# Transposing P by DMA, and reordering the accumulator scaling, the end and the feed-forward entry, in a fused transformer layer

### What does this kernel compute?

```python
def reference(x, w_qkv, b_qkv, w_out, b_out, gate_w, gate_scale, up_w, up_scale, down_w, down_scale):
    # x (4, 2048, 2048) f32; 16 heads of 128; gate_w, up_w (8192, 2048), down_w (2048, 8192) int 0..255
    x = layernorm(x + attention(x, w_qkv, b_qkv, w_out, b_out))     # causal, scores / sqrt(128)
    Wg, Wu, Wd = [(w.astype(f32) - 128.0) * s[:, None] for w, s in
                  ((gate_w, gate_scale), (up_w, up_scale), (down_w, down_scale))]
    g = einsum('bsh,ih->bsi', x, Wg)
    u = einsum('bsh,ih->bsi', x, Wu)
    y = einsum('bsi,hi->bsh', silu(g) * u, Wd)
    return layernorm(x + y)                                         # (v - mean) / sqrt(var + 1e-5)
```

### What does the change do?

In attention the transposes of P leave TensorE: SyncE issues one DMA transpose per tile from `Pb` (three buffers) to `Pt` (three buffers), the copies from PSUM go, the scores get four PSUM banks in place of three, P V has two banks, and P V of tile n - 2 is issued after the scores and projections of iteration n. In round six VectorE scales each part of the accumulator by the down scale after adding to it, where POOL did so in the last round; POOL still issues the residual's DMAs. At the end POOL adds `ACC` to the product, VectorE takes block statistics (bn_stats, bn_aggr) in place of the sum and ScalarE's square, and ScalarE scales all tiles. At the entry of the feed-forward the transposes of the normalised tiles stand inside the output projection's second half, the last tile's stand right behind the first product M4, and VectorE prepares the operands XS6, XS3, XS1, XS7 whole, after the last copy.

```diff
         S32 = [reg(AWa, 8192 * i, 2048, F32) for i in range(2)]
-        Pb2 = [reg(AWa, 16384 + 4096 * i, 2048, BF16) for i in range(2)]
-        Pt = reg(AWa, 24576, 2048, BF16)
+        Pb = [reg(AWa, 16384, 2048, BF16), reg(AWa, 20480, 2048, BF16), XS4[:, 0:2048]]
+        Pt = [reg(AWa, 24576, 2048, BF16), reg(AWa, 28672, 2048, BF16), XS4[:, 2048:4096]]
         xt = [reg(AWa, 8192 * i, 2048, F32) for i in range(3)]
         xnb = [reg(AWa, 24576 + 4096 * i, 2048, BF16) for i in range(2)]
-        HB = reg(AWa, 16384, 8192, BF16)
-        G0, G1, G2, G3, U0, U1, U2, YJ = [reg(AWa, 2048 * i, 512, F32) for i in range(8)]
+        HB = reg(AWa, 0, 8192, BF16)
+        G0, G1, G2, G3, U0, U1, U2 = [reg(AWa, 16384 + 2048 * i, 512, F32) for i in range(7)]
+        ybst = reg(AWa, 30720, 192, F32)
...
+            for n in range(NH * NQT):
+                s = n % 3
+                L = 256 * (n % NQT + 1)
+                e.wait_ge(pn_ok, n + 1)
+                if n >= 3:
+                    e.wait_ge(av_mm, n - 2)
+                    e.wait_ge(pt_dma[s], 16 * (n // 3))
+                e.dma_start_transpose(Pt[s][:, 0:L].rearrange("p (k q) -> p k q", q=128),
+                                      Pb[s][:, 0:L]).then_inc(pt_dma[s], 16)
...
-            def scale_acc(k, lo, hi):
-
-                for c in range(lo, hi):
-                    t = 2 * k + c // 4
-                    acc = ACC[:, t * 2048 + (c % 4) * 512: t * 2048 + (c % 4) * 512 + 512]
-                    e.tensor_tensor(acc, acc, wide[:, (c % 4) * 512:(c % 4) * 512 + 512], OP.mult).then_inc(zm_ok, 1)
-
             def residual(t):
 
-                e.wait_ge(zm_ok, 4 * t + 4)
+                e.wait_ge(zm_ok, 25 + t)
...
-                if k >= 0:
-                    scale_acc(k, 0, 1)
                 hidden(pr, "C12", 0, 1, U2, G2)
-                if k >= 0:
-                    scale_acc(k, 1, 3)
                 hidden(pr, "C11", 0, 0, U1, G0)
-                if k >= 0:
-                    scale_acc(k, 3, 4)
-                    residual(2 * k)
                 hidden(pr, "C22", 1, 1, U0, G3)
-                if k >= 0:
-                    scale_acc(k, 4, 8)
-                    residual(2 * k + 1)
-            for t in range(4):
-                y = YB[t]
-                e.wait_ge(ynmr_ok, t + 1)
-                e.tensor_scalar(y, y, yrstd[:, t:t + 1], ynmr[:, t:t + 1], OP.mult, OP.add).then_inc(yn_p, 1)
+                if pr >= NPAIR - 4:
+                    residual(2 * (pr - (NPAIR - 4)))
+                    residual(2 * (pr - (NPAIR - 4)) + 1)
+            for n, (t, oc) in enumerate(down_groups(NROUND - 1)):
+                if n == 31:
+                    break
+                y = YB[t][:, oc * 512:(oc + 1) * 512]
+                if oc == 0:
+                    e.wait_ge(xr_dma[t], 16)
+                e.wait_ge(ym_ok, n + 1)
+                e.tensor_tensor(y, y, ACC[:, t * 2048 + oc * 512: t * 2048 + oc * 512 + 512],
+                                OP.add).then_inc(yadd_ok, 1)
...
-                    if j >= 4:
-                        e.wait_ge(pb_tr, 4 * h + j - 3)
-                        e.activation(Pt[:, 1024:256 * (j + 1)], PTb[:, 0:256 * (j - 3)],
-                                     AF.Identity).then_inc(ptb_cp, 1)
...
+                e.wait_ge(ymv_ok, t + 1)
+                e.activation(ystd[:, t:t + 1], mv[:, 2 * t + 1:2 * t + 2], AF.Sqrt, bias=c_eps[:]).then_inc(ystd_ok, 1)
                 e.wait_ge(ynmr_ok, t + 1)
-                e.activation(YB[t], YB[t], AF.Identity, scale=yrstd[:, t:t + 1],
+                lo = 1024 if t == NQT - 1 else 0
+                e.activation(YB[t][:, lo:2048], YB[t][:, lo:2048], AF.Identity, scale=yrstd[:, t:t + 1],
                              bias=ynmr[:, t:t + 1]).then_inc(yn_a, 1)
...
+                if n >= 3:
+                    e.wait_ge(pt_dma[n % 3], 16 * (n // 3))
+                e.tensor_scalar_mul(Pb[n % 3][:, 0:L], S32[s][:, 0:L], rvec[:, s:s + 1]).then_inc(pn_ok, 1)
...
+            def attended(g):
+
+                h = g // 2
+                e.wait_ge(av_mm, 4 * g + 4)
+                e.tensor_scalar_add(Oattn[:, g * 512:(g + 1) * 512], ps[4 + g % 2][:],
+                                    bqkv_s[:, 32 + h:33 + h]).then_inc(o_cp, 1)
+
+            for n in range(NH * NQT):
+                if n >= 7 and n % 4 == 3:
+                    attended((n - 7) // 4)
+                if n + 2 < NH * NQT:
+                    scores(n + 2)
+                if n + 1 < NH * NQT:
+                    recip(n + 1)
+                if n + 2 < NH * NQT:
+                    row_max(n + 2)
+                if n + 1 < NH * NQT:
+                    normalise(n + 1)
+            attended(2 * NH - 1)
...
+                if t == NQT - 1:
+                    break
                 e.wait_ge(xn_ok, t + 1)
                 if t >= 2:
                     e.wait_ge(tr_mm, 2 * (t - 1))
@@ -603,9 +585,8 @@
                 if pr:
                     e.wait_ge(h_ok, 4 * pr - 1)
                 else:
-                    e.wait_ge(xs_dma[0], 48)
-                    e.wait_ge(xs_dma[1], 48)
-                    e.wait_ge(xb_ok, NQT)
+                    e.wait_ge(xs_dma[2], 32)
+                    e.wait_ge(tr_mm, 2 * NQT - 2)
                 copy_bank(pr, "S4g", "M4g", G0, bank("A", "g"))
                 if pr:
                     e.wait_ge(h_ok, 4 * pr)
@@ -639,33 +620,13 @@
                     down_cast(4 * r + 2)
                     down_cast(4 * r + 3)
 
-            def square(t):
-
-                e.wait_ge(ymean_ok, t + 1)
-                if t:
-                    e.wait_ge(ystd_ok, t)
-                e.activation(YSQ, YB[t], AF.Square, bias=ymean[:, t:t + 1], accum_out=yvar[:, t:t + 1])
-                e.drain().then_inc(ysq_ok, 1)
-                e.wait_ge(ysq_ok, t + 1)
-                e.activation(ystd[:, t:t + 1], yvar[:, t:t + 1], AF.Sqrt,
-                             scale=1.0 / D, bias=c_eps[:]).then_inc(ystd_ok, 1)
-
-            def scale_y(t):
-
+            for t in range(NQT):
+                e.wait_ge(ymv_ok, t + 1)
+                e.activation(ystd[:, t:t + 1], mv[:, 2 * t + 1:2 * t + 2], AF.Sqrt, bias=c_eps[:]).then_inc(ystd_ok, 1)
                 e.wait_ge(ynmr_ok, t + 1)
-                e.activation(YB[t], YB[t], AF.Identity, scale=yrstd[:, t:t + 1],
+                lo = 1024 if t == NQT - 1 else 0
+                e.activation(YB[t][:, lo:2048], YB[t][:, lo:2048], AF.Identity, scale=yrstd[:, t:t + 1],
                              bias=ynmr[:, t:t + 1]).then_inc(yn_a, 1)
-
-            for t in range(NQT - 1):
-                square(t)
-                if t >= 5:
-                    scale_y(t - 1)
-            scale_y(NQT - 2)
-            e.wait_ge(mv_ok, NQT + 1)
-            e.activation(ystd[:, NQT - 1:NQT], mv[:, 1:2], AF.Sqrt, bias=c_eps[:]).then_inc(ystd_ok, 1)
-            e.wait_ge(ynmr_ok, NQT)
-            e.activation(YB[NQT - 1][:, 1024:2048], YB[NQT - 1][:, 1024:2048], AF.Identity,
-                         scale=yrstd[:, NQT - 1:NQT], bias=ynmr[:, NQT - 1:NQT]).then_inc(yn_a, 1)
 
 
         @block.vector
@@ -678,17 +639,19 @@
             def scores(n):
                 j = n % NQT
                 s = n % 2
+                if n >= 2:
+                    e.wait_ge(pn_ok, n - 1)
                 for kc in range(KC_OF[j]):
                     c = s_count(n // NQT, j, kc)
                     nn = min(512, 256 * (j + 1) - kc * 512)
                     dst = S32[s][:, kc * 512: kc * 512 + nn]
                     e.wait_ge(s_mm, c)
                     if kc + 1 < KC_OF[j]:
-                        e.tensor_scalar(dst, ps[(c - 1) % 3][:, 0:nn], 0.0, -3.0e38, OP.add, OP.max,
+                        e.tensor_scalar(dst, ps[(c - 1) % 4][:, 0:nn], 0.0, -3.0e38, OP.add, OP.max,
                                         accum_out=mx4[:, 4 * s + kc:4 * s + kc + 1]).then_inc(s_cp, 1)
                     else:
 
-                        e.tensor_tensor_reduce(dst, ps[(c - 1) % 3][:, 0:nn], mask_s[:, 512 - nn:512],
+                        e.tensor_tensor_reduce(dst, ps[(c - 1) % 4][:, 0:nn], mask_s[:, 512 - nn:512],
                                                1.0, -3.0e38, OP.add, OP.max,
                                                accum_out=mx4[:, 4 * s + kc:4 * s + kc + 1]).then_inc(s_cp, 1)
 
@@ -708,7 +671,9 @@
                 L = 256 * (n % NQT + 1)
                 s = n % 2
                 e.wait_ge(rv_ok, n + 1)
-                e.tensor_scalar_mul(Pb2[s][:, 0:L], S32[s][:, 0:L], rvec[:, s:s + 1]).then_inc(pn_ok, 1)
+                if n >= 3:
+                    e.wait_ge(pt_dma[n % 3], 16 * (n // 3))
+                e.tensor_scalar_mul(Pb[n % 3][:, 0:L], S32[s][:, 0:L], rvec[:, s:s + 1]).then_inc(pn_ok, 1)
 
             scores(0)
             row_max(0)
@@ -716,24 +681,25 @@
             recip(0)
             row_max(1)
             normalise(0)
-            for h in range(NH):
```

(252 more changed lines are left out.)

32 lines of the change are left out of this document (9 added, 23 removed).

### What does the profiler show before the change?

How to read it: one execution, slowest core, us unless ns; L and a number is a source line. 1 busy time by engine, 2 the same in 40 slices (tenths; PEclk the granted TensorE clock), 3 DMA queues, 4 the chain that set the end, 5 groups by cost and what they waited for, 6 DMA issues and landing times.

```text
span 2238.7 us, 35662 instructions; the slowest of 8 cores (2226.7 to 2238.7 us)
## 1 busy us (share of the span) xinstructions
PE 2109.6 (94%) x12512; PEld 1128.6 (50%) x12512; DVE 1369.5 (61%) x2295; ACT 850.6 (38%) x1104; POOL 341.6 (15%) x257
## 2 busy tenths in 40 slices
PE   2899999999999968989999999999999999999885
PEld 1566776667766644444444444444444444444332
DVE  0155555555555574588477486585684874866777
ACT  0143443444434441135254163253351541632434
POOL 2000000000000013312022021021120220212551
PEclk9999999999999979999999999999999999999998
DMA  9712222121221193321011111011110111100543
GB/s 166 105 20 44 33 39 39 20 45 33 39 39 20 20 170 121 132 95 57 19 48 48 31 64 29 29 58 38 48 48 19 48 48 38 57 29 29 132 85 151
DMA packets 36139, 130.60 MB, mean 58 GB/s; under 512 B 3712, under 2 KB 11904, under 8 KB 30720
## 3 DMA queue, kind: packets, MB, share of 16 engines
q0 software_dynamic: 18832, 59.77, 15.0%
q1 hardware_dynamic: 17136, 68.55, 9.2%
HBM read 153.48 MB, written 16.78 MB: 76 GB/s over the span
## 4 chain that ended last, share of the span: by engine, by line
PE 88%; DMA 5%; DVE 3%; issue 2%; POOL 1%; another core or an unknown queue 0%; ACT 0%; DVEq 0%; ACTq 0%; POOLq 0%; SPq 0%
PE ps L1116 32%; PE ps L1168 19%; PE ps L961 10%; PE ps L987 10%; PE ps L975 5%; PE ps L1102 5%; PE ps L1029 3%; PE ps L1071 3%; PE ps L1004 3%; DMA AXa<-wout 2%; DMA AXa<-xkv 2%; DVE wst L786 1%; DMA stgu<-wu 0%; POOL AXa L437 0%
## 5 line engine op out<-in xcount | busy, mean ns | idle before, releaser
L1116 PE MATMUL ps<-AZa,wst 128*128 128x512 bf16 x3072 | 677.4, 382 | 19.8 <-DVE AWa L822 7.8
L1116 PEld LDWEIGHTS ps<-AZa,wst 128*128 128x128 bf16 x3072 | 301.7, 98 | 390.0 <-issue 34.7
L1168 PE MATMUL ps<-AZa,AWa 128*128 128x512 bf16 x2048 | 443.3, 379 | 0.0
L429 POOL TENSOR_TENSOR AWa<-AWa 128x512 bf16<-128x512 f32 x128 | 198.8, 1562 | 946.3 <-ACT AWa L586 946.3
L778 DVE SCALAR_TENSOR_TENSOR wst<-stgu 128x1024 bf16<-128x1024 uint8 x192 | 312.9, 1652 | 24.4 <-PE ps L1116 15.0
L1168 PEld LDWEIGHTS ps<-AZa,AWa 128*128 128x128 bf16 x2048 | 200.4, 98 | 241.6
L961 PE MATMUL ps<-AXa,wst 128*128 128x512 bf16 x1024 | 236.8, 385 | 45.2 <-DMA AXa<-xkv 40.4
L887 DVE TENSOR_TENSOR AXa<-ps,AXa 128x512 f32<-128x512 f32 x192 | 130.6, 691 | 189.9 <-PE ps L1168 189.9
L987 PE MATMUL ps<-wst,AXa 128*128 128x256 bf16 x2048 | 233.4, 273 | 1.2 <-DMA wst<-wv 1.2
L987 PEld LDWEIGHTS ps<-wst,AXa 128*128 128x128 bf16 x2048 | 200.2, 98 | 31.2 <-issue 1.6
L724 DVE COPY AWa<-ps 128x1024 bf16<-128x1024 bf16 (+3 forms) x128 | 75.4, 589 | 202.8 <-PE ps L1029 202.8
(11 more groups left out here) (98 smaller groups left out, 1762.1 us busy)
## 6 DMA issues: line engine op xcount, KB each, us to landing
wst<-wqk POOLq DMA_DIRECT2D x32, 512.0 KB, 5.6
stgu<-wg SPq DMA_DIRECT2D x32, 512.0 KB, 3.6
stgu<-wu SPq DMA_DIRECT2D x32, 512.0 KB, 4.6
stgd<-wd SPq DMA_DIRECT2D x32, 512.0 KB, 5.3
AXa<-xkv POOLq DMA_DIRECT2D x16, 512.0 KB, 47.9
wst<-wv POOLq DMA_DIRECT2D x8, 1024.0 KB, 9.3
AXa<-wout POOLq DMA_DIRECT2D x8, 1024.0 KB, 31.6
AWa<-xq SPq DMA_DIRECT2D x8, 1024.0 KB, 5.0
```

Of the source, the lines that this page charges most:

```text
L429: e.tensor_tensor(HB[:, k * 1024 + th * 512: k * 1024 + th * 512 + 512], up, gate, OP.mult).then_inc(h_ok, 1)
L1116: r = e.matmul(out, slot[n % NSLOT][:, dc * 128:(dc + 1) * 128], x[:, dc * 512:(dc + 1) * 512], start=(first and dc == 0), stop=(dc == 7), ...
L1168: m = e.matmul(ps[DOWN_BANKS[n % 8]][:], HB[:, kk * 1024 + t * 128: kk * 1024 + t * 128 + 128], wd[:, kk * 512:(kk + 1) * 512], start=(kk ...
```

### How long did it take before?

| | before |
|---|---|
| time, median of 3 runs (lowest to highest) | 2240.64 us (2240.23 to 2240.84) |
| profiled execution: its time, span of the slowest core | 2240.3 us, 2238.7 us |
| spans of the eight cores | 2226.7 to 2238.7 us |
| PE busy | 2109.6 us (94%) |
| DVE, ACT, POOL busy | 1369.5 us (61%), 850.6 us (38%), 341.6 us (15%) |
| chain that ended last, by engine | PE 88%, DMA 5%, DVE 3%, issue 2%, POOL 1% |
| 200 to 300 us: PE, DVE, ACT busy; clock; DMA share | 100.0, 54.2, 40.6 us; 1.00; 0.25 |
| 300 to 400 us: the same; DMA rate | 100.0, 56.0, 40.3 us; 1.00; 0.20; 33 GB/s |
| PE waits: transposes of P for the normalised P (L711), largest in the last two heads | 15.6 us |
| PE waits: output projection for its weights | 10.6 us |
| PE wait: first products of the feed-forward for a transposed tile (L757) | 4.9 us |
| last stretch, one 128x512 operation: DVE product L915; POOL product L437 | 687 ns; 1683 ns |

### What happened to the run time?

The kernel now needs 2.2% less time.

| | before | after |
|---|---|---|
| time, median | 2240.43 us | 2191.26 us |
| ratio, 95% interval | | 0.978, 0.9761 to 0.9799 |
| profiled execution: its time, span of the slowest core | 2240.3, 2238.7 us | 2190.29, 2188.0 us |
| PE, DVE, ACT, POOL busy | 2109.6, 1369.5, 850.6, 341.6 us | 2038.8, 1305.1, 801.6, 327.2 us |

The change made the kernel 49 us faster; 75 us were forecast.

What follows compares the result with a forecast made beforehand. The prediction took TensorE to set the pace in the attention heads, then the output-weight load to bound the chain. Its terms, 59 - 10 + 4 + 15 - 2 + 9 = 75 us saved, gave 2166 us, range 2140 to 2225.

Steps and rivals of the forecast that it cites:

- transposes leave TensorE up to the last projection: Attention heads before the last projection ends: 14.6 heads of 72 transposes at 56 ns leave TensorE's path, 59 us gained.
- last two heads, contention with the output weights: Heads 14 and 15: savings hidden; transposes (3.5 MB) share DMA engines with the output-weight load (16.8 MB), 10 us lost.
- entry of the feed-forward: Feed-forward entry: TensorE loses about 6 us there, of which the change was to give back 4 us.
- last round, less the cost in round six: Last round: about 15 us back without POOL's scaling; round six: 2 us lost to VectorE's 32 products of 0.69 us.
- the end: After TensorE's last work: VectorE's 1.19 us sums exceed TensorE's pace; with POOL adding at 1.68 us, 9 us gained.
- strongest way to a slower kernel: Attention: at 100 ns a transpose row instead of under 70, DMA waits total about 920 us; kernel some 2400 us.
- Two tiles of delay: Steady attention heads: delaying P V by two tiles, some 8 us, should cover the DMA transposes.

### Why the time fell by 49 us and not by 75

The largest single cause of the measured gain is the removal of TensorE's transposes of P from heads in which TensorE sets the pace: the last projection group ended at 724.2 us instead of 782.6, 58.4 us earlier, on the same core. The main cause of the shortfall is what follows: the transposes of the last tiles wait behind the packets of the output weights, and 38.1 of the 58.4 us are lost there. With the attention part alone the kernel took 2220.65 us, 19.9 us less than before. The remaining 29.4 us, more than half of the net gain, come from the scaling in round six and the new end, less what the new entry costs.

Point by point, on one core, forecast and measured:

| step of the prediction | forecast | measured |
|---|---|---|
| transposes leave TensorE up to the last projection | 59 us gained | 58.4 us gained |
| last two heads, contention with the output weights | 10 us lost | 38.1 us lost |
| entry of the feed-forward | 4 us gained | 8.1 us lost |
| last round, less the cost in round six | 13 us gained | 20.7 us gained |
| the end | 9 us gained | 14.1 us gained |
| sum | 75 us | 47.0 us (49.2 us in the medians) |

The misses partly cancel, and that is luck: the wrong sign at the entry cost 12 us against the forecast, and the two last steps brought 13 us more than forecast. What is left is almost exactly the miss of 28 us in the last two heads.

**The steady heads: right.** The prediction took the price of a transpose from the chain, 16 in 0.89 us, and multiplied by the 72 of a head and 14.6 heads before the last projection. That held to 0.6 us. The 14.6 counts a head's tiles as equal: the trace of before has 1038 transposes up to the last projection group on this core, which is 14.4 heads, and 1038 x 0.0556 us = 57.7 us. It would not have held with the mean of 219 ns that the groups show for one such matmul, 16 of which follow one another in 0.89 us, nor with their busy time, 54.7 us for 738 or 74 ns each. The condition was that the DMA keeps up. The DMA view of the changed kernel, 300 to 700 us, core 3 (packets, MB, share of 16 engines; then the issues with the median us to landing):

```profile
q1 hardware_dynamic: 90720, 22.62, 39.8%
q0 software_dynamic: 3346, 14.23, 23.3%
...
AWa<-AWa SPq DMA_TRANSPOSE x51, 4.3
XS<-XS SPq DMA_TRANSPOSE x25, 3.7
```

The packet of a 256-byte row took 0.398 x 16 x 400 us / 90720 = 28 ns on average, and a transpose lands in some 4 us. The prediction's strongest way to a slower kernel needed 100 ns a row all through attention; it did not come. Two tiles of delay cover 4 us easily: until 700 us TensorE waits for no transpose.

**The last two heads: the step that failed.** The prediction saw that the chain goes from the last projection through the load of the output weights, that the savings of the last tiles are hidden under it, and that both now share the DMA engines. It charged this sharing with 10 us, for 3.5 MB beside 16.8 MB; that is about what the bytes give, 3.5 / 16.8 of a load of 49 us. The runs show a sharing by packets. In 22 us of the stall the load's queue moved 839 packets of 4 KB and the transposes' queue 838 packets of 256 bytes, so a row passed each engine every 16 x 22 / 838 = 0.42 us, though its own packet took only 41 ns of that (0.098 x 16 x 22 / 838). A tile of 14 blocks is 1792 rows, 112 on each engine: 112 x 0.42 = 47 us, an estimate, and this tile landed 57.3 us after its issue, as it was issued only 4.4 us behind another that took 28.2 us. The issue was held too: SyncE needed 36.7 and 20.1 us for issuing two of the transposes, where 1.2 us is usual, so the tile that VectorE had normalised at 731.6 us was issued only at 765.9 us.

TensorE waited 64.8 us in four waits. Before, the last tiles needed no DMA and ran under the load for nothing; now most of their work is done after it. Two runs bear this out. With the load held back until the last transpose had landed, the waits for transposes fell from 67.4 to 13.3 us, the tiles took 38.6 us, the load 60 us behind them, and the kernel took 2188.78 us, no more than with both at once. With the same load cut into runs of 1 KB, the two queues still moved about as many packets as each other, a row passed every 0.115 us, the 57.3 us became 19.4 us, and the kernel took 2178.35 us. From the last projection group to the output projection it then took 75 us on this core, against 94.6 us with runs of 4 KB and 56.5 us before: half of the loss came back. What makes up the other half was not tested.

The Trainium skill, "DMA: Bandwidth & Descriptors", section "Queues, rings and completion order", says that an engine goes round the queue rows that have work and drains one packet from each before it switches. The traces agree, in the packets that the profile counts: 839 against 838, and 1535 against 1531 with smaller ones from 740 to 750 us.

**The entry: the wrong sign.** The prediction counted TensorE's idle time there, 6 us, and credited the reorder with most of it, without laying out VectorE's new order. In the changed kernel VectorE prepares all four operands, 4096 elements and 2.3 us each, between the last tile's copies and the difference C21 that the product M3 needs. TensorE waits 6.4 us for it, where before it waited 4.9 us for the last tile. Inside the output projection the transposes now stand 24 matmuls earlier, 5 us, and in four of the seven cases TensorE comes before ScalarE's normalised tile and waits about 0.8 us. With the old order of the entry put back as a whole the kernel took 2183.77 us, 7.5 us less.

**The last round: right cause, undersized.** In the kernel before TensorE waited 16.4 us on this core in the last round, 10.2 us for VectorE's operands and 6.2 us for ScalarE's copies. The trace shows how POOL's scaling causes this. Timeline before, core 3:

```profile
2068.66 7.71 DVE L786 TENSOR_TENSOR wst<-stgu 128x1024 bf16<-128x1024 uint8 x1
...
2070.07 5.22 POOL L437 TENSOR_TENSOR AXa<-AXa,wide 128x512 f32<-128x512 f32 x4
...
2077.12 13.98 PE L1116 MATMUL ps<-AZa,wst 128*128 128x512 bf16 x64 [3.93 <-DVE AWa L822]
```

L786 is VectorE's difference of two weight blocks. All 96 of them between 1100 and 1980 us took 1.21 to 1.23 us. Of the last round's 16, two took 7.7 and 7.6 us beside POOL's products, and TensorE waited 3.9 us right behind each. ScalarE's copies waited up to 4.3 us for POOL in the same stretches. With the scaling gone from the last round these waits are gone, every such difference takes 1.21 to 1.23 us, and the clock stands at 1.00 where it had fallen to 0.83. The prediction took back 15 us; the waits and the slow stretches behind them were worth more, 20.7 us net of round six. The cost in round six was forecast at 2 us and does not show: the last down projection but one takes its 55.4 us as before. No run changed the scaling alone; with the attention part alone, where POOL still scales in the last round, the waits stayed at 20.9 us and a difference again took up to 7.6 us.

**The end: right direction, one reading wrong, undersized.** The stretch behind the last matmul fell from 23.7 to 9.6 us. The prediction gave VectorE 1.19 us for each sum. That is a mean of two very different cases. Timeline before, core 3:

```profile
2203.05 2.05 POOL L475 TENSOR_SCALAR AZa<-AZa,yrstd,ynmr 128x2048 f32<-128x2048 f32 x1 [2.47 <-DVE ynmr L908]
2203.62 2.02 DVE L922 SCALAR_TENSOR_TENSOR wst<-wst,AXa 128x512 f32<-128x512 f32 x1
...
2206.35 0.69 DVE L922 SCALAR_TENSOR_TENSOR wst<-wst,AXa 128x512 f32<-128x512 f32 x1
```

Of the 28 sums on this core 23 took 0.69 us; the four beside which POOL was scaling a tile took 2.0 us each, and one beside POOL's last product took 2.7 us. So it was not the sum that made VectorE slower than TensorE's 1.73 us a group, as 0.69 + 0.69 us is less, but in part POOL's work beside it. In the changed kernel ScalarE scales the tiles. The prediction also gave POOL's addition the 1.68 us of its product in the kernel before, almost TensorE's pace, and so kept some lag. It took 1.27 us. How the 14.1 us divide between these was not tested.

### What carries over to other kernels?

Work that was moved from TensorE to DMA had two prices here: 28 ns a row in the steady stretch, and 0.42 us a row where another transfer with packets of 4 KB filled the engines. List the bulk loads that run beside it before the forecast, and where the small transfer is the urgent one, cut the bulk load into small runs or start it later. When an entry or another hand-over is reordered, write down the new order of the engine that feeds TensorE with the durations of each operation; idle time alone does not say which way it goes. Before a mean duration enters a sum, look at the shortest and the longest: 1.19 us was 0.69 us and 2.0 us.

### What did the runs show of the hardware?

- The rows of a DMA transpose between SBUF tiles, 256 bytes each, took 28 ns of packet time each while other loads had 23% of the engines' time, and a tile landed in some 4 us. Beside a load with 4 KB packets a row passed each engine every 0.42 us, and two tiles landed after 28.2 and 57.3 us. The load is not slowed by it: its eight transfers landed within 55.5 us of their issue beside the transposes and within 55.3 us alone (the second figure from the run with the load held back).
- TensorE's clock was 0.50 (1.2 GHz) from 740 to 780 us, where it was all but idle, and 0.90 on average from 820 to 840 us, when it was busy again. The first 104 matmuls of the output projection took 25.1 us where 0.216 us each make 22.5 us, 2.6 us more. The kernel before paid nearly the same: 23.9 us for 100 of them in place of 21.6 us.
- VectorE's operations with two inputs in SBUF were held up beside POOL's: a difference of 1.21 us took 7.71 us beside POOL's products, and a sum of 0.69 us took 2.02 us beside POOL's scaling of a tile. VectorE's operations with one input in PSUM kept their 0.68 us there. POOL's product on 128x512 f32 took between 1.25 and 2.3 us in the last round of the kernel before, and its addition 1.27 us at the end of the changed one. The Trainium skill, "SBUF — State Buffer", section "SBUF: two separate sides", says that VectorE and GpSimd hold a shared port pair in turn for whole instructions, among others where VectorE has two SBUF inputs. The traces of the kernel before agree: the sum of 2.02 us ended 0.5 us after POOL's scaling of 2.05 us that had begun 0.6 us ahead of it.
